# Another sequence of steps on every engine of a fused attention and feed-forward kernel

### What does this kernel compute?

```python
mod = (silu(c) @ wmod).reshape(16, 6, 1, -1)          # sa, ca, ga, sb, cb, gb
h = layernorm(x) * (1 + ca) + sa                      # x: 16 x 256 x 128
x = x + ga * causal_attention(h, Wq, Wk, Wv, Wo)      # 16 heads, d_k 8, d_v 64
h = layernorm(x) * (1 + cb) + sb
for l in range(2):                                    # the layers of the ffn part
    q, k, v = split(shift_token(h) @ wqkv[l])         # 8 heads of 64
    q, k = rotary(l2norm(q) * qs, l2norm(k) * ks)
    h = h + local_attention(q, k, v, window=64) @ wo[l]
    a, g = split(layernorm(shift_token(h)) @ w1[l] + b1[l])
    h = h + (a * gelu(g)) @ w2[l] + b2[l]
x = x + gb * h
```

### What was edited?

Only the four strings of ORDER are replaced. Each generator takes the same steps in the same order among themselves; how the steps of different generators interleave on an engine is different.

```diff
 ORDER = {
     "pe": (
-        "aaaasaasatatatsbtbtvtbbtstbtbtstvtbtbtsvtaataatvtaaaatsatatstatatavtatatvtabbatatvtsatbbbavsbbbtbtbv"
-        "tbbtbavaaabbaabbbaasabbaaasatatatvtbbvabbabbaaabbsbaabbbsbbbtbbbbbtstbvbtstvaataavtabatbvabbababaabb"
-        "bbabb"),
+        "aaaasaaasatatstbtbtvtbbtstbbtvtstbtbtvtaatstaaatvtaaatsatatstatvtavtabtbatbatatvatabtsatabvsbbbtbtbv"
+        "tbbtaavbbaabaabbbaasbabaaasatatatvtavbbbbabbaaabbsababbbsbbtbbbbbbtstbbvtsvtaaatavtabtavbabbababaabb"
+        "bbbab"),
     "act": (
-        "aaaaaaeeeaeekeaeebebkeebbbbecbkeeeeeckeebeceekeceaeakeaeaeacakaeaeeceakaaacaeaecebbebbbbbbaabbbbaabb"
-        "eeaeaeaaaabbaaaabaabebbebebbbebbbbbbebeeeaaababbb"),
+        "aaaaaaeeaeeakeeebebkeebbbbecbekeeeceebkeeecekeceeaakeeeaeceeaekaecaaakaacaaaaeceebbebbbbbbaabbbbabab"
+        "eeeaaeaaaabbaaaabaaebbbebebbbbbbbebbeeeeaaabbabb"),
     "dve": (
-        "aaammmmarmmarmmkrakmkrmmbmkrkbmkmrmmkbkrmmrkmmrkmbmkkmrkmarkrmmkmmarkmkxxkaaxraxxxakmmkxrmkxaarakakm"
-        "kmrmrbkmrkbrckyykyybbcbyyabbbbyyabmaaamarmmrkarxxakxraxkcakxxcbaaxxabambbbmbmryybyybrbyybrmyybbkbbkr"
-        "mmkrckmrkcmrkarckkacabaaabbbbbab"),
+        "aaammmamramrmmmkarkmkmrmbmkbrkkmmmrmbkrkmkmrbmmrkkmkmrmkmrakrmmkmmakrmmkxakxrmmaxxrxkraxkaakaxaxakkm"
+        "kmrmrbkmkrbrckbykyyycbyybabbbyybabmaaamarmmrkxxrxkrxkckaaacxxbaaxaxabambbbmbmryybyyryybrbmbyybbbkbkm"
+        "rkmckrmrckmrkarckkacbaaabbbbabab"),
     "pool": (
-        "nnnlnnnnllnnnlnnnanaaananaaannnnbbbbbbbbnnnanaaaaaaanbnbbnbbbbbnnnnn"),
+        "nnlnlnnlnnnnlnnnnnannaaaaaaannnnbbbbbbbbnnnnaaaaaaaanbnnbbbbbbbnnnnn"),
 }
```

More of the change, by code:

```diff
@@ L87 @@
     "pe": (
-        "aaaasaasatatatsbtbtvtbbtstbtbtstvtbtbtsvtaataatvtaaaatsatatstatatavtatatvtabbatatvtsatbbbavsbbbtbtbv"
-        "tbbtbavaaabbaabbbaasabbaaasatatatvtbbvabbabbaaabbsbaabbbsbbbtbbbbbtstbvbtstvaataavtabatbvabbababaabb"
-        "bbabb"),
+        "aaaasaaasatatstbtbtvtbbtstbbtvtstbtbtvtaatstaaatvtaaatsatatstatvtavtabtbatbatatvatabtsatabvsbbbtbtbv"
+        "tbbtaavbbaabaabbbaasbabaaasatatatvtavbbbbabbaaabbsababbbsbbtbbbbbbtstbbvtsvtaaatavtabtavbabbababaabb"
+        "bbbab"),
     "act": (
-        "aaaaaaeeeaeekeaeebebkeebbbbecbkeeeeeckeebeceekeceaeakeaeaeacakaeaeeceakaaacaeaecebbebbbbbbaabbbbaabb"
-        "eeaeaeaaaabbaaaabaabebbebebbbebbbbbebeeeaaababbb"),
+        "aaaaaaeeaeeakeeebebkeebbbbecbekeeeceebkeeecekeceeaakeeeaeceeaekaecaaakaacaaaaeceebbebbbbbbaabbbbabab"
+        "eeeaaeaaaabbaaaabaaebbbebebbbbbbbebbeeeeaaabbabb"),
     "dve": (
-        "aaammmmarmmarmmkrakmkrmmbmkrkbmkmrmmkbkrmmrkmmrkmbmkkmrkmarkrmmkmmarkmkxxkaaxraxxxakmmkxrmkxaarakakm"
-        "kmrmrbkmrkbrckyykyybbcbyyabbbbyyabmaaamarmmrkarxxakxraxkcakxxcbaaxxabambbbmbmryybyybrbyybrmyybbkbbkr"
-        "mmkrckmrkcmrkarckkacabaaabbbbbab"),
+        "aaammmamramrmmmkarkmkmrmbmkbrkkmmmrmbkrkmkmrbmmrkkmkmrmkmrakrmmkmmakrmmkxakxrmmaxxrxkraxkaakaxaxakkm"
+        "kmrmrbkmkrbrckbykyyycbyybabbbyybabmaaamarmmkrxxrxkrxkckaaacxxbaaxaxabambbbmbmryybyyryybrbmbyybbbkbkm"
+        "rkmckrmrckmrkarckkacbaaabbbbabab"),
     "pool": (
-        "nnnlnnnnllnnnlnnnanaaananaaannnnbbbbbbbbnnnanaaaaaaanbnbbnbbbbbnnnnn"),
+        "nnlnlnnlnnnnlnnnnnannaaaaaaannnnbbbbbbbbnnnnaaaaaaaanbnnbbbbbbbnnnnn"),
 }
```

### Where does the old version spend its time?

The page is one execution under the profiler, slowest core; times in us unless marked ns, Lnnn a source line. Parts: engine busy times, 40 slices in busy tenths (PEclk is TensorE's granted clock), DMA queues, the critical chain, the costliest instruction groups (busy, mean ns, idle before and its releaser), DMA issues.

```text
span 171.8 us, 3865 instructions; the slowest of 8 cores (170.6 to 171.8 us)
## 1 busy us (share of the span) xinstructions
PE 154.2 (90%) x1279; PEld 103.6 (60%) x1279; DVE 129.8 (76%) x497; ACT 118.8 (69%) x390; POOL 76.1 (44%) x98
## 2 busy tenths in 40 slices
PE   7998999999988999989788999988996579999993
PEld 5884565667643567755455765746752267867682
DVE  0368789973899985498997699967589968977553
ACT  2469899998466984956147997237699847653853
POOL 0003856694654798233227327551415766340000
DMA  5999910000000002000002000001100020000001
GB/s 96 241 351 324 310 47 0 4 0 0 2 4 0 4 17 48 0 6 0 0 0 61 4 0 0 4 0 30 35 4 0 0 61 4 0 0 6 0 0 61
DMA packets 3251, 7.39 MB, mean 43 GB/s; under 512 B 544, under 2 KB 1696, under 8 KB 3104
## 3 DMA queue, kind: packets, MB, share of 16 engines
q1 hardware_dynamic: 2800, 6.63, 13.3%
q10 hardware_dynamic: 432, 0.53, 1.2%
HBM read 5.84 MB, written 0.26 MB: 36 GB/s over the span
## 4 chain that ended last, share of the span: by engine, by line
PE 63%; DVE 21%; ACT 10%; issue 3%; POOL 1%; DVEq 0%; ACTq 0%
PE ps_t L468 9%; PE ps_d L604 7%; PE ps_d L587 7%; PE ps_v L488 7%; PE ps_d L647 4%; PE ps_v L413 4%; PE ps_s L436 4%; DVE rot L990 3%; DVE rot L273 3%; PE ps_d L630 3%; DVE probT L883 3%; PE ps_d L570 3%; DVE ss L959 3%; PE ps_s L452 3%; PE ps_d L517 2%
## 5 line engine op out<-in xcount | busy, mean ns | idle before, releaser
L374 POOL TENSOR_TENSOR prob_causal<-prob_causal,inv_causal 128x256 f32<-128x256 f32 (+1 forms) x32 | 25.7, 829 | 27.8 <-DVE inv_causal L890 27.8
L883 DVE COPY probT<-ps_t 128x384 f32<-128x384 f32 (+1 forms) x40 | 24.2, 604 | 8.4 <-PE ps_t L468 8.1
L680 ACT ACTIVATE prob_causal<-prob_causal,nmx_causal 128x128 f32<-128x128 f32 x64 | 28.3, 450 | 1.9 <-DVE nmx_causal L848 1.9
L380 POOL TENSOR_TENSOR prob_local<-prob_local,inv_local 128x512 f32<-128x512 f32 x16 | 16.7, 1041 | 27.7 <-DVE inv_local L894 27.7
L604 PE MATMUL ps_d<-w_qkv,hs 128*128 128x512 f32 x48 | 25.0, 616 | 4.0 <-DVE rot L273 3.7
L688 ACT ACTIVATE prob_local<-prob_local,nmx_local 128x128 f32<-128x128 f32 x64 | 24.8, 392 | 2.6 <-DVE nmx_local L863 2.6
L863 DVE CUSTOM_DVE_ANT_0 prob_local<-ps_s,masks,rn 128x128 f32<-128x128 f32 x64 | 18.4, 347 | 8.9 <-PE ps_s L452 8.9
L388 POOL TENSOR_TENSOR rot<-rot 128x512 f32<-128x512 f32 x16 | 20.4, 1272 | 3.8 <-DVE rot L273 3.6
L468 PEld LDWEIGHTS ps_t<-tables,prob_causal 128*128 128x128 f32 x96 | 10.3, 140 | 12.2 <-DVE probT L883 6.0
L468 PE MATMUL ps_t<-tables,prob_causal 128*128 128x128 f32 x96 | 16.9, 285 | 0.7 <-POOL prob_causal L374 0.5
L394 POOL TENSOR_TENSOR rot<-rot,rn 128x256 f32<-128x256 f32 x16 | 9.8, 614 | 17.4 <-DVE rn L977 16.9
(11 more groups left out here) (122 smaller groups left out, 329.3 us busy)
## 6 DMA issues: line engine op xcount, KB each, us to landing
w_qkv<-in_wqkv SPq DMA_DIRECT2D x1, 1536.0 KB, 12.9
vl<-vl SPq DMA_DIRECT2D x8, 128.0 KB, 2.3
w<-in_w SPq DMA_DIRECT2D x1, 768.0 KB, 14.9
w_v<-in_wv SPq DMA_DIRECT2D x1, 512.0 KB, 7.6
w_oa<-in_wo_a SPq DMA_DIRECT2D x1, 512.0 KB, 8.5
w_ol<-in_wo_l SPq DMA_DIRECT2D x1, 512.0 KB, 13.5
w<-in_w SPq DMA_DIRECT2D x1, 384.0 KB, 15.8
tables<-in_tables SPq DMA_DIRECT2D x1, 320.0 KB, 8.2
```

Source lines behind the costliest of these rows:

```text
L374: last = nc.gpsimd.tensor_tensor(p, p, inv[0][:, two, t:t + 1].broadcast_to(p.shape), ALU.mult)
L380: nc.gpsimd.tensor_tensor(p, p, inv[1][:, i % NR[1], :].rearrange("p (w b) -> p w b", b=1).broadcast_to(p.shape), ALU.mult).then_inc(norme ...
L680: A(p[:, cols], p[:, cols], ACT.Exp, scale=-1.0, bias=nmx[0][:, slot, t:t + 1], accum_out=sums[0][:, slot, t:t + 1]).then_inc(exped, 1)
L883: V_.tensor_copy(probT[m][:, i % NPT[m], :], ps_t[:, 0:n]).then_inc(kept, 1)
```

### How long did it take before?

| what | value |
|---|---|
| median of 3 runs | 173.59 us (173.39 to 173.62) |
| span of the profiled execution, slowest core | 171.8 us (cores: 170.6 to 171.8) |
| granted TensorE clock, all cores | 1.000 |
| TensorE matmul busy | 154.2 us, 90% |
| VectorE busy | 129.8 us, 76% |
| ScalarE busy | 118.8 us, 69% |
| GpSimd busy | 76.1 us, 44% |
| chain that ended last | TensorE 63%, VectorE 21%, ScalarE 10%, issue 3% |

### Faster or slower?

Run time went up by 0.72%.

The changed kernel takes 174.78 us (median; 174.51 to 174.95) against 173.58 us before. The ratio is 1.0072, with a 95% interval of 1.006 to 1.0085: slower by 1.2 us. The span of the profiled execution went from 171.8 to 173.1 us, and the granted TensorE clock is 0.998 to 1.0 on all cores, so TensorE's clock does not explain the difference. Of all executions reported here one was slow (190.5 us, with a granted clock of 0.82 on two cores, of the first experiment's kernel), and it is left out of that kernel's ratio.

The account below looks back on a forecast made before the run. TensorE was seen as nearly always occupied until about 72 us, VectorE's order as deciding from 75 us. Gains of 0.6 + 1.0 + 0.6 = 2.2 us, taken as 1.8 for new waits, gave 171.8 us, 8 in 10 between 169.6 and 174.1.

Parts of the forecast that it names:

- VectorE's order decides from 75 us on: From 75 us the chain of waits runs through VectorE in several stretches, whose order decides; gains summed to 2.2 us.
- The copies of turned probabilities ahead of sequence 0's sums: VectorE, 104 to 109 us: copies before sums take out 0.59 and 0.41 us; sequence 1's y1T about 1.0 us earlier.
- The context copy ahead of a sum: VectorE at 84 us: one of two square sums goes behind the copy that releases the output projection; about 0.6 us less.
- The third rotary pair ahead of a sum: VectorE at 131.72 us: sequence 1's third rotary pair, which TensorE's products wait for, goes before a 0.59 us sum; 0.6 us less.
- The rival named in the prediction: Sequence 0's postponed sum holds its squares buffer, third square about 2 us later; about 174.6 us; slower by over 0.2%: 0.22.

Follow-up runs that it names:

- the first experiment: The changed kernel with ScalarE's last letters put back ("abb" to "bab" before the last b), all else the same: 173.52 us, ratio 0.9996 to the kernel before.

### Why was the prediction wrong?

The prediction was 171.8 us, between 169.6 and 174.1, and faster. It measured 174.78 us against 173.58.

The main cause is ScalarE's table loads, three of 1.28 us more than before. At the end of the kernel the load that sequence 0 writes (line 789, the tables of both Ln and Exp) came, by the new order, one step later, behind Ln and Exp of sequence 1's last norm. Gelu's tables were active then, so Ln got a load of 1.28 us and Exp another one, and that second load lies on the chain that ends last, from 162.84 to 164.12 us. Putting only these two letters back brought the changed kernel from 174.78 to 173.52 us; making only this transposition in the kernel before brought that from 173.56 to 174.75 us. A third load, at 124 us, cost another 1.05 us.

**The step that failed: the terms were taken from VectorE's order alone, and ScalarE's new order was priced at nothing.** The prediction held that VectorE's order decides from 75 us on; it added 0.6, 1.0 and 0.6 us of gain to 2.2, took off 0.4 for new waits, and gave ScalarE's string neither a term nor a rival. The runs showed 2.3 us of loss there (1.26 at the end, 1.05 in the middle) and 1.1 us of gain in all the rest. The generators do take the same steps, but a table load that ScalarE gets without being told is no step of a generator: it follows from which function ran before, and so from the order. The profile before showed the loads, 1.28 us each, two of them on its chain ahead of Gelu.

The ledger by runs, the kernel before at 173.56 us:

| what | us |
|---|---|
| the new order without any additional load | 172.47 (-1.1) |
| with the load in the middle, at 124 to 128 us | 173.52 (+1.05) |
| with those at the end, the changed kernel | 174.78 (+1.26) |

**The copies of turned probabilities ahead of sequence 0's sums, 1.0 us.** The term was mis-sized, and its sign depends on the surroundings. Made alone in the kernel before, it moved y1T of sequence 1, the residual sum behind its first local attention, by 0.25 us (113.94 to 113.69), since TensorE's old order has products of 1.05 us between the halves of the output projection there. And it made the kernel 0.7 us slower: hT, the normed value behind y1T, took 0.98 instead of 0.41 us beside a GpSimd addition that the delayed norms had moved there. With the new order of all engines around it and no additional load, this stretch was worth 0.5 to 0.6 us (172.47 us with it, 173.08 without).

**The context copy ahead of a sum, 0.6 us.** In the new order without additional loads the copy stands 10.16 us behind the first residual step of sequence 1 (74.03 to 84.19), before 10.83 us (74.41 to 85.24): 0.67 us, as forecast. But sequence 0's y1T follows at 12.62 us instead of 12.73. The sum only changed places with the copy and still stands ahead of y1T on a VectorE that has no idle time there.

**The third rotary pair ahead of a sum, 0.6 us.** The same: the third pair stands 3.14 us behind the first instead of 3.79, 0.65 us earlier, and the fourth 6.82 instead of 6.92, 0.1 us.

Both of the last two made together in the kernel before gave 176.25 us instead of a gain. The other sum, which the prediction saw ahead of the copy, also stands ahead of the rotary steps that TensorE's next products wait for. With TensorE's old order that wait of 0.79 us became 1.91 us, and on three cores the granted clock fell to 0.50 for about 3 us. In the changed kernel, with TensorE's new order beside it, the wait is 0.44 us.

**The rival named in the prediction** (a postponed sum holds the buffer of squares, sequence 0's heads come later, 174.6 us) came near the measured time by chance. Its wait is real, and longer than the 2 us it gave: ScalarE idles for 4.50 us, and the third square starts at 110.45 us, before at 107.20. But the kernel without the additional loads has the same idle time of 4.50 us, and is 1.1 us faster than the kernel before. Where the postponed sums did cost time, it was through hT and not through sequence 0's heads.

**VectorE's work was not the same either.** It has 3.7 us more of busy time with the same 497 instructions, and the kernel without additional loads has it too (133.5 against 129.8 us). It lies in three kinds of steps that read and write SBUF only: hT 1.8 us, the squares of the inverse norms (rsq) 1.3, the bounds of the sums (ss) 0.6. hT of the local layers, before and after:

```profile
L916 DVE TENSOR_SCALAR hT<-xn,cols 128x256 f32<-128x256 f32 x4 | 1.7, 432 | 0.1
L916 DVE TENSOR_SCALAR hT<-xn,cols 128x256 f32<-128x256 f32 x4 | 2.8, 698 | 0.1
```

Each of the long ones stands beside a GpSimd instruction. What they cost in all was not measured.

The net gain of 1.1 us of the new order is shown; 0.5 to 0.6 us of it is the stretch at 104 to 112 us. Which letters bring the other half stays open, and the prediction's two other terms were not tried by themselves in the new order. That GpSimd stretches hT is read from where the two coincide, in four kernels at this place; no run took GpSimd's additions away by themselves.

### What carries over to other kernels?

Before an engine's order is changed, write down what an instruction inherits from the one ahead of it, ScalarE's tables above all, and count the engine's instructions in both traces: 393 against 390 pointed to the cause. Work that is moved from ahead of one step to behind it, on an engine without idle time, stands ahead of the next step; follow the gain to the next step on the chain before it is counted. A piece of a new order that is tried alone, with the other engines on the old one, can even have the other sign: one stretch of VectorE's cost 0.7 us so, and gained 0.5 to 0.6 with the rest.

### What did the runs show of the hardware?

A load between Ln and Exp. After Gelu, Ln and Exp each had a load of 1.28 us, although one load serves both: with the load that the kernel writes at line 789 ahead of Ln (161.06 us), Exp had none. The Trainium skill, "ScalarE: Activation LUTs", section "Table sets: the hidden batching unit", counts one load for ln and then exp, as one set holds both; this trace has two (161.03 and 162.84 us), so the measurement decides: with automatic loads it was two, with a written load ahead one. Its section "What ACT_TABLE_LOAD costs" gives 1283 ns for the load and about 1380 ns for a drain. The trace agrees on the load, and shows no drain on either side of it: it starts 0.02 us behind Ln's end (162.82 us), and Exp starts at 164.14 us, 0.02 us behind the load's end.

VectorE beside GpSimd. The step hT, from SBUF to SBUF with scalars, took 0.41 us with GpSimd idle and 0.98 to 0.99 us beside a GpSimd addition; xn, which reads PSUM and stands just ahead, kept its 0.41 us with a GpSimd operation running as well. Where they coincide, hT ends about 0.15 us behind the addition: 119.43 us against 119.29 in the kernel where only the copies of turned probabilities were put first. It is not hT alone: rsq, 128x16 with both operands in SBUF, took 0.17 us at 109.60 us in the kernel before, with GpSimd idle, and 0.61 us (109.56 to 110.17) in the changed kernel with both loads and the 104 to 112 us stretch put back, where a GpSimd addition ends at 110.14 us. It looks as if VectorE got on only when GpSimd was done. The Trainium skill, "GPSIMD Engine Reference", section "Key points", states that GpSimd shares its SBUF interfaces with VectorE, with contention for VectorE's instructions in a mode that uses two ports or with two SBUF inputs. The trace agrees in where it happens: rsq has two SBUF inputs; in which mode hT ran no run shows.

TensorE's clock. In the kernel before with VectorE's order around 84 and 132 us alone replaced, an idle time of 1.91 us behind a busy stretch was followed by a granted clock of 0.50 on three cores and by 1.00 on the five others, in one execution and at the same place of the program. In each of the three other executions three or four cores, not the same ones, had a mean clock of 0.99.
